# Clearing and starting the semaphores between the stages of a two-layer decoder

**Profiler page.** One profiled execution on the slowest core, in us unless ns is written; L12 is line 12 of the kernel. 1 busy time (PEld: TensorE's weight loads), 2 busy tenths in 40 slices (PEclk: granted clock), 3 DMA queues, 4 the chain that ended last, 5 costly groups with the idle time before them and its releaser, 6 DMA issues. The chain is left out here.

```text
span 1947.9 us, 44561 instructions
## 1 busy us (share of the span) xinstructions
PE 1808.4 (93%) x17091; PEld 1542.9 (79%) x17091; DVE 1335.0 (69%) x3641; ACT 659.6 (34%) x1523; POOL 266.7 (14%) x200
## 2 busy tenths in 40 slices
PE   5999999689777999999999889988999999999998
PEld 4888778567566888988888767766888888888887
DVE  4656664467658898988988848855765666666564
ACT  2444443244353112212321236635333223233322
POOL 3222223311010000000000058711000000000000
PEclk9999999799978999999999989988999999999999
DMA  4000000222023000000000130000121111112101
GB/s 163 2 1 0 0 0 1 48 64 58 10 74 69 7 0 5 5 5 0 5 5 0 37 86 3 1 23 22 28 34 16 28 20 22 27 16 32 16 0 44
DMA packets 139267, 47.75 MB, mean 25 GB/s; under 512 B 108178, under 2 KB 138418, under 8 KB 139186
## 3 DMA queue, kind: packets, MB, share of 16 engines
q1 hardware_dynamic: 139186, 46.66, 10.5%
HBM read 42.43 MB, written 4.19 MB: 24 GB/s over the span
## 5 line engine op out<-in xcount | busy, mean ns | idle before, releaser
L2985 ACT ACTIVATE m_silu<-m_gate 128x512 f32<-128x512 f32 x136 | 81.5, 600 | 379.3 <-PE m_gate L621 379.3
L3066 DVE TENSOR_TENSOR m_act_up<-m_silu,m_up 128x512 f32<-128x512 f32 x136 | 93.5, 688 | 168.7 <-PE m_up L621 124.9
L3050 DVE SCALAR_TENSOR_TENSOR g_x<-m_y,m_combine,g_x 128x256 f32<-128x256 f32 x272 | 118.9, 479 | 51.8 <-PE m_y L621 50.2
L237 ACT ACTIVATE a_prob<-a_score,a_neg_max 128x128 f32<-128x128 f32 x256 | 90.7, 367 | 162.5 <-DVE a_neg_max L227 162.5
L621 PE MATMUL f_act<-f_hT_pair_high,f_kiT_high 128*128 128x256 f32 x448 | 127.9, 285 | 0.3
L2561 PE MATMUL f_out<-f_ko,f_gel 128*128 128x256 f32 x512 | 123.8, 391 | 2.1 <-issue 1.4
L621 PE MATMUL f_act<-f_hT_pair_low,f_kiT_high 128*128 128x256 f32 x448 | 124.9, 279 | 0.0
L621 PE MATMUL f_act<-f_hT_pair_high,f_kiT_low 128*128 128x256 f32 x448 | 124.3, 278 | 0.0
L2622 ACT ACTIVATE f_gel<-f_act 128x512 f32<-128x512 f32 x128 | 76.7, 599 | 123.9 <-PE f_act L621 103.3
L2561 PE MATMUL f_turn<-f_ko,f_gel 128*128 128x256 f32 x512 | 112.1, 379 | 0.0
L2561 PEld LDWEIGHTS f_turn<-f_ko,f_gel 128*128 128x128 f32 x512 | 97.2, 190 | 13.2
(11 more groups left out here) (439 smaller groups left out, 5204.4 us busy)
## 6 DMA issues: line engine op xcount, KB each, us to landing
f_gel<-in_L_ffn_key_in SPq DMA_DIRECT2D x16, 256.0 KB, 4.9
f_ko<-in_L_ffn_key_out SPq DMA_DIRECT2D x2, 2048.0 KB, 19.4
g_shared<-in_ctx SPq DMA_DIRECT2D x8, 256.0 KB, 2.7
fp_wq_nat<-in_L_ffn_w_q SPq DMA_DIRECT2D x8, 256.0 KB, 3.1
h_kept<-fp_hT SPq DMA_DIRECT2D x8, 256.0 KB, 2.6
g_shared<-h_kept SPq DMA_DIRECT2D x8, 256.0 KB, 3.0
g_ctx_next<-in_ctx SPq DMA_DIRECT2D x8, 256.0 KB, 2.7
g_ctx_all<-in_ctx SPq DMA_DIRECT2D x1, 2048.0 KB, 9.6
```

The lines of the kernel that those rows point to most:

```text
L237: last = act.activation(self.prob[:, u % 4, j, :], self.score_bank[u % 2][:, j // 2, (j % 2) * P:(j % 2 + 1) * P], ACT.Exp, bias=self.neg_ ...
L2985: act.activation(silu[:, m, :], gate_bank[m][:, :], ACT.Silu).then_inc(silu_ready[m].sem, 1)
L3050: last = dve.scalar_tensor_tensor(x[:, tile, :], y_bank[n][:, t * D:(t + 1) * D], weight, x[:, tile, :], ALU.mult, ALU.add)
L3066: dve.tensor_tensor(act_up[:, m, :], silu[:, m, :], up_bank[m][:, :], ALU.mult) \
```

**Timings so far.**

| what | before |
|---|---|
| time, median of 3 executions | 1943.78 us (1942.63 to 1947.22) |
| the profiled execution | 1949.56 us |
| its span | 1947.9 us |
| TensorE (PE) busy | 1808.4 us (93%) |
| VectorE (DVE) busy | 1335.0 us (69%) |
| ScalarE (ACT) busy | 659.6 us (34%) |
| GpSimd (POOL) busy | 266.7 us (14%) |
| mean granted clock of TensorE | 0.967 |

**Task.**

```python
x = x + _L0_attn_ref(_layernorm(x), w_q, w_k, w_v, w_u, b_u)          # causal attention, 16 heads
x = x + _L0_xattn_ref(_layernorm(x), ctx, ctx, ...)                   # attention in chunks of 64
x = x + _L0_ffn_ref(_layernorm(x), gamma, beta, w_q, keys, key_in, key_out)  # product keys, top 8
x = x + _L1_attn_ref(_layernorm(x), Wq, ..., Wg1, bg1, Wg2, bg2)      # normed q and k, gated heads
x = x + _L1_xattn_ref(_layernorm(x), ctx, W, b)                       # aligned attention
x = x + _L1_ffn_ref(_layernorm(x), gate_w, ..., w_gate, w_up, w_down) # 16 experts, top 8, one shared
```

**Patch.** A scope's clear now sorts the numbers of its semaphores and clears each run of neighbouring numbers with one instruction. The first increments of the counting semaphores are dealt out in turn to SyncE, VectorE, ScalarE, GpSimd and TensorE, and where a scope has counting semaphores an all-engine barrier follows them, ahead of the block. The gated stage's own `counts_begun`, with its one increment and four waits, is taken out.

```diff
     def _clear(self):
 
-        for sem in self.sems:
-            self.nc.sync.sem_clear(sem)
+
+        numbers = sorted(sem.num for sem in self.sems)
+        first = numbers[0]
+        for number, following in zip(numbers, numbers[1:] + [None]):
+            if following != number + 1:
+                self.nc.sync.sem_clear(range(first, number + 1))
+                first = following
         self.nc.all_engine_barrier()
 
     def block(self):
 
-        for signal in self.counted:
-            self.nc.sync.sem_inc(signal.sem, 1)
+        nc = self.nc
+        engines = (nc.sync, nc.vector, nc.scalar, nc.gpsimd, nc.tensor)
+        for n, signal in enumerate(self.counted):
+            engines[n % len(engines)].sem_inc(signal.sem, 1)
+        if self.counted:
+            nc.all_engine_barrier()
         self.ctx.callback(self._clear)
         return self.ctx.enter_context(self.nc.Block())
...
-        counts_begun = s.sem("counts_begun")
...
         @block.sync
         def _(sp):
-            sp.sem_inc(counts_begun, 1)
             load_next(sp)
 
         @block.gpsimd
         def _(pool):
-            pool.wait_ge(counts_begun, 1)
```

More of the change, by code:

```diff
@@ L1329, in _ @@
         def _(pe):
-            pe.wait_ge(counts_begun, 1)
             def produce(i, name, par):
@@ L1431, in _ @@
         def _(act):
-            act.wait_ge(counts_begun, 1)
             def empty(i, name, n, par):
@@ L1493, in _ @@
         def _(dve):
-            dve.wait_ge(counts_begun, 1)
             def empty(i, name, n, par):
```

**Estimate beforehand.** The prediction took the kernel between stages to be bound by SyncE alone, clearing semaphores one by one. 1943.8 us less 11.8 us for the clears, with the first increments summing to nothing, gave 1932 us, range 1928 to 1937.5.

**After the run.** Change in run time: -0.81%.

| | before | after |
|---|---|---|
| median | 1945.66 us (1942.63 to 1952.0, 8 executions) | 1929.49 us (1928.42 to 1937.23, 8 executions) |
| ratio | | 0.9919, 95% interval 0.9902 to 0.9935 |
| the profiled execution, its span | 1949.56 us, 1947.9 us | 1936.66 us, 1934.9 us |
| TensorE, VectorE busy | 1808.4, 1335.0 us | 1807.5, 1334.9 us |

The ratio stands for 15.8 us less (12.6 to 19.1), 0.8%; the two profiled executions differ by 13.0 us of span. The engines did the same work in both. The time goes with TensorE's mean granted clock: three of the eight executions of the kernel after, the profiled one among them, took 1936.7 to 1937.2 us at 0.968 to 0.969 of full clock, the other five 1928.4 to 1929.7 us at 0.971 to 0.975.

What follows compares the result with a forecast made beforehand.

Steps and rivals of the forecast that it cites:

- Each clear costs about 54 ns and none is hidden: Between stages and at the kernel's end: 238 single clears on SyncE, about 54 ns each, none hidden, about 12.9 us.
- A range clear costs about as much as a single one, some 20 of them in all, gain 11.8 us: At the stages' ends: two or three ranges per stage, some 20 clears, 1.1 us in all; gain about 11.8 us.
- Dealing out the semaphores' first increments over five engines, with a barrier behind them, sums to nothing: At six starts: experts gain 0.7 us, first stage 0.4, gated 0.3; chunked, product-key, aligned lose 0.45 each; sum nothing.
- The time between the stops stays what it was: Inside the stages: an unstated assumption; the forecast took only the clears' 11.8 us off 1943.8 us.

**Why the time came out as predicted, and why the gain was larger.**

The main cause of the gain is that SyncE no longer clears 238 semaphores one at a time between stages while all five engines wait. 16 range clears took their place, and the stops fell from 15.5 to 4.3 us of the span, 11.2 us. With the ranges alone, and the first increments left as they were, the kernel ran at 0.9912 (0.9890 to 0.9933) of the time before, the whole change at 0.9922 on the same chip; with each semaphore cleared twice it ran at 1.0080 (1.0054 to 1.0105).

- **Each clear costs about 54 ns and none is hidden.** Right. With each semaphore cleared twice, 84 clears in a row took 4.5 us where 42 had taken 2.2, and the kernel was 10.5 to 20.5 us slower. Only the last 46, at the kernel's end, stand further apart, about 60 ns.
- **A range clear costs about as much as a single one, some 20 of them in all, gain 11.8 us.** Right in substance: 16 of them. A range is not quite at the price of one: 79 ns over the 33 semaphores of the causal stage, against 25 ns for a single clear (54 with the space behind it). The stops gave 11.2 us where 11.8 had been forecast.
- **Dealing out the semaphores' first increments over five engines, with a barrier behind them, sums to nothing.** Slightly mis-sized. The barrier behind them was put at 0.2 us and the start of each stage at 0.4 to 0.5 us; in the gated stage that barrier held SyncE for 0.5 us (1137.0 to 1137.5), and VectorE began the aligned stage 0.86 us behind the clears instead of at once. By the traces, read to 0.1 us, the starts changed by -0.45 us (causal), +0.75 (chunked), +0.65 (product keys), +0.2 (gated), +0.75 (aligned) and -0.65 (experts), about +1.25 us in sum. With the increments dealt out alone the kernel was 0.6 to 6.4 us slower.
- **The time between the stops stays what it was.** This was taken for granted, and it is the step that failed. The forecast gain of 11.8 us lies below the measured interval, 12.6 to 19.1 us. The time of 1929.49 us lies in the range of 1928 to 1937.5 because that was wide enough, and, by luck, because the forecast started from a median of 1943.8 us where eight executions gave 1945.66. What was missed goes with TensorE's granted clock. In the profiles the stage of aligned attention took 68.8 us after the change and 70.1 before, with the added barrier already paid in it: the clock, at half in both when the stop ahead of it began, was back at full 4.6 us behind the stop instead of 9.2. With the ranges alone the clock did not fall there at all, and the stage took 66.2 us. In four profiles with range clears ahead of it that stage took 66.2 to 68.8 us, in four with single ones 70.1 to 71.8.

That the shorter stop is what brings the clock back sooner is not shown. With only the 24 clears ahead of that stage made ranges it took 67.8 us, and with ranges everywhere but there 70.3 us, each in one profile, which speaks for it. With each semaphore cleared twice, though, the stop was the longest of all, 2.9 us, and the clock was back after 4.6 us, as in the changed kernel; the stage took 70.4 us because of 11.1 us at half clock at its end. And with only those 24 made ranges the clock was still full when the stop began, though nothing ahead of it had been changed.

The Trainium skill, page "TensorE: Matmul & The Clock Gate", section "Part 1: The HAM clock gate", says that the gate follows TensorE's recent activity at two levels, and that the number of slow matmuls at a kernel's start differs between runs of one kernel. The aligned stage of the kernel before agrees with the first: 0.50 of full clock in the 9.2 us behind the stop, in which TensorE was busy for 9.1 us, and 1.00 in the 58 us after them. No run here looked at the kernel's start; between stages the changed kernel varies in a like way, as its chunked stage took 165.7 us at a clock of 0.88 in one profile and 162.5 at 0.91 in the other.

What stays open: 11.2 us from the stops and 1.3 us from the aligned stage make 12.5 of the 13.0 us between the two profiles, but the ratio of all executions stands for 15.8. Single profiles can't give the rest: between them the preparation varied from 35.7 to 39.1 us and the chunked stage from 158.6 to 165.7 us. The granted clocks of all executions on one chip give an estimate. The kernel before had 0.9673 of full clock in the mean of 17 executions; those at 0.965 and 0.966 took 1949.4 to 1952.2 us, those at 0.969 and 0.970 took 1942.4 to 1947.1, about 1.6 us for each 0.001. With the ranges alone the mean was 0.9723, with the whole change 0.9715 (6 executions each). Of these rises of 0.0050 and 0.0042 about half, 0.0026 and 0.0022, is the stops themselves, which held 11.6 us at half clock before and 1.6 and 3.1 us after. The other half comes to some 4 and 3 us, and together with 11.9 and 11.2 us of shorter stops to some 16 and 14 us, where 17.2 and 15.2 were measured by the ratios. By this estimate the gain beyond the stops is in the main a higher clock in the stages. Why it is higher is open: with ranges everywhere but ahead of the aligned stage, on another chip, the clock rose by 0.0009 alone, no more than shorter stops give by themselves.

**What to carry to other kernels.**

What one engine does one by one between two barriers is on the path in full, however short each piece: count the instructions there and take their spacing (54 ns), not their duration (25 ns). Take work out of such a stop before spreading it over engines; here spreading came with a barrier of its own, and the two together saved nothing. And read the granted clock beside every time, of all executions and not of one profile: part of a gain, or of a loss, may lie there, and stages of one kernel differ by some us with it.

**What the runs showed of the hardware.**

- A clear over a range takes longer the more semaphores it covers, but little: 31 ns for 2, 63 ns for 22, 79 ns for 33, 95 ns for 34 in the changed kernel, and 65, 80 and 82 ns for the last three with the ranges alone (25 to 30 ns for one). The counts are those of the single clears at the same places before.
- Single clears follow each other at 54 ns, first increments on SyncE at about 60 ns (19 from 1357.4 to 1358.5 us), more than two and more than three times the duration shown for each (25 and 17 ns). The 46 clears at the kernel's end took 2.7 us before, and 3.2 and 3.4 us in two other kernels that have the same 46; why is not known.
- In both profiles of the changed kernel the clears' barrier behind the chunked and behind the aligned stage held SyncE 0.5 us, where it held it about 0.2 us elsewhere; these two stops came to 0.7 and 0.7 to 0.8 us, against 0.4 us with the ranges alone. Only SyncE leaves late: the other engines left the one behind the chunked stage at 534.5 us, SyncE at 534.8. Why is not known.
- Around the stop behind the gated stage TensorE's granted clock stood at one of two levels, 0.50 or 1.00. In the kernel before it fell to half at 1280.7 us, 2.8 us ahead of that stop, after a stretch (1279.0 to 1280.6 us) in which TensorE was busy for 0.6 of 1.6 us.
